# Packing the four expert numbers of a tile into one integer in a mixture-of-experts kernel

### Which function is being tuned?

```python
probs = softmax(einsum('bld,de->ble', xn, gate_w))
w, idx = top_k(probs, 2);  w = w / sum(w)
cw = sum(w[..., None] * one_hot(idx, E), axis=2)
h = gelu(einsum('bld,edh->eblh', xn, w1) + b1)
out_e = einsum('eblh,ehd->ebld', h, w2) + b2
return einsum('ble,ebld->bld', cw, out_e) + residual
```

### What does the change do?

- `tile_e` becomes one row of 18 packed numbers (four bits for each lane) and 72 single ones. VectorE compares one block to a partition (`block_cmp`, 128 x 7) and reduces that; two small TensorE products bring the 72 counts into one row, packed by `lane_place` (powers of 16) and single by the identity; VectorE copies the row as integers.
- TensorE, VectorE and ScalarE load one packed number (`experts_of`) and take the lanes out by shift and mask. SyncE still loads four single numbers for a tile.
- TensorE loads the number twice a tile, once for `up` and once for `down`, both ahead of `hidden`; before, each load stood at the head of its product.
- VectorE's loop is turned, so that a load comes first, then the weighing of the tile before, then the copies.
- The target rows and `slot_e` are computed after the first lane copies. Three small operations on `choice_1` become two and move from GpSimd to VectorE.

```diff
+        def experts_of(engine, j):
+            told = engine.value_load(tile_e[0:1, at(j, 1)], min_val=0, max_val=(E - 1) * ((1 << 4 * LANES) - 1) // 15)
+            return [(told >> (4 * b)) & (E - 1) for b in range(LANES)]
...
-            pool.wait_ge(place_ready, 1)
-            weigh(pool.tensor_tensor(choice_1[:, 1], slot_tile[:, 0], slot_tile[:, 1], ALU.subtract))
-            weigh(pool.tensor_scalar(choice_1[:, 1], choice_1[:, 1], 0.0, float(TOK), ALU.is_equal, ALU.mult))
-            weigh(pool.tensor_tensor(choice_1[:, 1], choice_1[:, 1], choice_1[:, 0], ALU.add))
...
+            pe.wait_ge(block_e_ready, 1)
+            pe.matmul(bank_k[0:1, 0:TILES], block_e[0:BLOCKS], lane_place[0:BLOCKS, :], start=True, stop=True)
+            pe.matmul(bank_k[0:1, TILES:TILES + BLOCKS], block_e[0:BLOCKS], ident[0:BLOCKS, 0:BLOCKS], start=True, stop=True).then_inc(packed, 1)
...
-            def up(j):
-                e = pe.value_load(tile_e[0:1, 0, at(j, 1)], min_val=0, max_val=E - 1)
+            def up(j, e):
...
-            def down(j):
-                e = pe.value_load(tile_e[0:1, 0, at(j, 1)], min_val=0, max_val=E - 1)
+            def down(j, e):
...
                     j = 2 * r + par
+                    down_e = experts_of(pe, j)[0]
+                    if more or par == 0:
+                        up_e = experts_of(pe, j + 1)[0]
                     hidden(j)
                     if more:
                         rows_transposed(j + 2, par, r + 1)
                     if more or par == 0:
-                        up(j + 1)
-                    down(j)
+                        up(j + 1, up_e)
+                    down(j, down_e)
...
+            link(dve.scalar_tensor_tensor(choice_1[:, 1], slot_tile[:, 0], 0.0, slot_tile[:, 1], ALU.add, ALU.is_equal))
+            dve.scalar_tensor_tensor(choice_1[:, 1], choice_1[:, 1], float(TOK), choice_1[:, 0],
+                                     ALU.mult, ALU.add).then_inc(tile_eq_ready, 1)
...
-            dve.tensor_tensor(block_cmp[:].rearrange("p b j e -> p (b j) e"),
-                              block_row[:].rearrange("p b j -> p (b j)").unsqueeze(2).to_broadcast([P, LANES * TILES, E - 1]),
-                              ends.to_broadcast([P, LANES * TILES, E - 1]), ALU.is_ge)
...
-            dve.tensor_copy(tile_e[:], block_f[:]).then_inc(tile_ready, 1)
+            link(dve.tensor_scalar(block_cmp[:], ends, block_start[:], None, ALU.is_le))
+            dve.tensor_reduce(block_e[:], block_cmp[:], AX.X, ALU.add).then_inc(block_e_ready, 1)
...
+            dve.wait_ge(packed, 1)
+            dve.tensor_copy(tile_e[:], bank_k[0:1, 0:TILES + BLOCKS]).then_inc(tile_ready, 1)
+
+            def targets():
...
+            def tile(j, par, round_, first=False):
+                others_ = round_ + par
+                experts = experts_of(dve, j + 2)
+                if not first:
+                    weighted(j - 1, 1 - par, others_ - 1)
+                keep_weight(j + 1, 1 - par, others_)
+                lane_weights(j + 2, 0, experts)
+                hidden(j + 1, 1 - par, others_)
+                rows_transposed(j + 2)
+                lane_weights(j + 2, 1, experts)
...
-            experts = lane_experts(0)
+            experts = experts_of(dve, 0)
             lane_weights(0, 0, experts)
+            targets()
             rows_transposed(0)
-            lane_weights(0, 1, experts)
+            experts = experts_of(dve, 1)
+            lane_weights(0, 1, experts_of(dve, 0))
             keep_weight(0, 0, 0)
-            experts = lane_experts(1)
             lane_weights(1, 0, experts)
...
-                experts = lane_experts(j)
+                experts = experts_of(act, j)
                 lane_weights(j, 0, experts)
                 gelus(j)
```

More of the change, by code:

```diff
@@ L271, in program @@
         unfilled = reuse(TILES)
[L273 to L280, removed]
+        block_start, lane_place = sb("block_start", [P, 1]), sb("lane_place", [P, TILES])
+        BLOCKS = LANES * TILES
+        block_cmp = reuse(E - 1)
+        block_e = reuse(1)
         slot_no = sb("slot_no", [P, TILES])
-        slot_cmp = in_kb(TILES, 0)
+        slot_cmp = picks[:].rearrange("p k t e -> p (k t e)")[:, 0:TILES * (E - 1)].rearrange("p (j e) -> p j e", e=E - 1)
         slot_e = reuse(TILES)
-        tile_e = sb("tile_e", [P, LANES, TILES], I32)
+        tile_e = sb("tile_e", [1, TILES + BLOCKS], I32)
         xg = reuse(2, ROW)
@@ L327, in program @@
         max_ready, exp_ready, oh_ready, rank_done = (sem(n) for n in ("max_ready", "exp_ready", "oh_ready", "rank_done"))
+        block_e_ready, packed = sem("block_e_ready"), sem("packed")
         tile_ready, cw_ready, source_ready = sem("tile_ready"), sem("cw_ready"), sem("source_ready")
@@ L345, in program @@
         late_logits = bank_s[1][:, 0:(T - EARLY) * E].rearrange("p (t e) -> p t e", e=E)
+        def experts_of(engine, j):
+            told = engine.value_load(tile_e[0:1, at(j, 1)], min_val=0, max_val=(E - 1) * ((1 << 4 * LANES) - 1) // 15)
+            return [(told >> (4 * b)) & (E - 1) for b in range(LANES)]
         block = stack.enter_context(nc.Block())
-        CONSTS, TABLES, HEADS_MADE = 18, 10 + LANES, 9
+        CONSTS, TABLES, HEADS_MADE = 18, 12 + LANES, 9
         @block.sync
@@ L397, in biases @@
             def biases(j, par):
-                experts = [sp.value_load(tile_e[0:1, b, at(j, 1)], min_val=0, max_val=E - 1) for b in range(LANES)]
+                experts = [sp.value_load(tile_e[0:1, at(LANES * j + TILES + b, 1)], min_val=0, max_val=E - 1) for b in range(LANES)]
                 after(sp, h_ready, 2 * (j - 1))
@@ L496, in tables @@
                                 allow_small_or_imprecise_dtypes=True))
+                table(pool.iota(block_start[:], pattern=[[0, 1]], base=0, channel_multiplier=BLOCK,
+                                allow_small_or_imprecise_dtypes=True))
+                table(pool.memset(lane_place[:], 0.0))
                 for b in range(LANES):
-                    table(pool.iota(block_row[:, b, :], pattern=[[P, TILES]], base=BLOCK * b, channel_multiplier=0,
-                                    allow_small_or_imprecise_dtypes=True))
+                    table(pool.affine_select(out=lane_place[:], in_=lane_place[:], compare_op=ALU.not_equal, fill=float(16 ** b),
+                                             base=-b, pattern=[[-LANES, TILES]], channel_multiplier=1))
                 table(pool.iota(slot_no[:], pattern=[[P, TILES]], base=0, channel_multiplier=1,
@@ L1092, in down @@
                     last.then_inc(down_done, 1)
+            first = experts_of(pe, 0)[0]
             rows_transposed(0, 0, 0)
-            up(0)
+            up(0, first)
             rows_transposed(1, 1, 0)
@@ L1435, in _ @@
                               slot_tile[:].rearrange("p k t -> p (k t)").unsqueeze(2).to_broadcast([P, N, TILES]),
-                              ALU.is_equal).then_inc(tile_eq_ready, 1)
+                              ALU.is_equal)
+            link(dve.scalar_tensor_tensor(choice_1[:, 1], slot_tile[:, 0], 0.0, slot_tile[:, 1], ALU.add, ALU.is_equal))
+            dve.scalar_tensor_tensor(choice_1[:, 1], choice_1[:, 1], float(TOK), choice_1[:, 0],
+                                     ALU.mult, ALU.add).then_inc(tile_eq_ready, 1)
             dve.wait_ge(place_ready, 1)
@@ L1441, in _ @@
                                   ALU.is_equal).then_inc(places_ready, 1)
-            ends = ends_from_0[:, 1:E].unsqueeze(1)
-            link(dve.tensor_tensor(slot_cmp[:], slot_no[:].unsqueeze(2).to_broadcast([P, TILES, E - 1]),
-                                   ends.to_broadcast([P, TILES, E - 1]), ALU.is_ge))
-            dve.tensor_tensor(block_cmp[:].rearrange("p b j e -> p (b j) e"),
-                              block_row[:].rearrange("p b j -> p (b j)").unsqueeze(2).to_broadcast([P, LANES * TILES, E - 1]),
-                              ends.to_broadcast([P, LANES * TILES, E - 1]), ALU.is_ge)
-            link(dve.tensor_reduce(slot_e[:], slot_cmp[:], AX.X, ALU.add))
-            link(dve.tensor_reduce(block_f[:].rearrange("p b j -> p (b j)"), block_cmp[:].rearrange("p b j e -> p (b j) e"),
-                                   AX.X, ALU.add))
-            dve.tensor_copy(tile_e[:], block_f[:]).then_inc(tile_ready, 1)
+            ends = ends_from_0[:, 1:E]
+            link(dve.tensor_scalar(block_cmp[:], ends, block_start[:], None, ALU.is_le))
+            dve.tensor_reduce(block_e[:], block_cmp[:], AX.X, ALU.add).then_inc(block_e_ready, 1)
             dve.wait_ge(inverse_done, 1)
@@ L1458, in _ @@
             dve.tensor_scalar(source_i[:], source_i[:], TOK - 1, None, ALU.bitwise_and).then_inc(source_ready, 1)
[L1459 to L1462, removed]
+            dve.wait_ge(packed, 1)
+            dve.tensor_copy(tile_e[:], bank_k[0:1, 0:TILES + BLOCKS]).then_inc(tile_ready, 1)
+            def targets():
```

(43 more changed lines are left out.)

### Where does the old version spend its time?

One profiled execution on the slowest core, in us unless ns is written; L12 is line 12 of the kernel. 1 busy time (PEld: TensorE's weight loads), 2 busy tenths in 40 slices (PEclk: granted clock), 3 DMA queues, 4 the chain that ended last, 5 costly groups with the idle time before them and its releaser, 6 DMA issues.

```text
span 366.6 us, 11228 instructions
## 1 busy us (share of the span) xinstructions
PE 292.4 (80%) x3606; PEld 179.5 (49%) x3607; DVE 251.8 (69%) x578; ACT 228.3 (62%) x385; POOL 174.8 (48%) x237
## 2 busy tenths in 40 slices
PE   2988879898887786387387999999999999998940
PEld 1775647676575554276122455444444444444520
DVE  2578937796879788857957767676767676767610
ACT  2335775767576778444171778877777777776850
POOL 5127545471828676725631254444444444443352
PEclk9999999999999999765588999999999999999996
DMA  8917049197094210002435244444444443443310
GB/s 228 249 41 232 17 144 288 50 315 267 4 301 160 71 46 4 0 2 73 161 103 129 60 113 108 101 99 101 99 101 99 101 101 100 101 98 88 85 12 1
DMA packets 31436, 40.81 MB, mean 111 GB/s; under 512 B 6886, under 2 KB 26476, under 8 KB 31404
## 3 DMA queue, kind: packets, MB, share of 16 engines
q1 hardware_dynamic: 14812, 19.06, 17.8%
q10 hardware_dynamic: 10544, 16.78, 13.8%
q0 software_dynamic: 6048, 4.55, 8.0%
HBM read 36.13 MB, written 6.85 MB: 117 GB/s over the span
## 4 chain that ended last, share of the span: by engine, by line
DVE 38%; PE 24%; issue 14%; DVEq 10%; ACT 6%; POOL 3%; DMA 2%; ACTq 1%; POOLq 1%; SPq 0%
DVEq L1475 7%; DVE arena L1482 6%; DVE probs L1471 5%; DVE xr L1482 4%; PE score_banks L1060 4%; PE bank_o L855 3%; ACT arena L1550 3%; PE bank_p L704 3%; PE score_banks L796 2%; PE bank_tr L704 2%; PE bank_o L1085 2%; DVE rmax L1146 2%; DVE probs L1153 2%; DVE wproj L1509 1%; DVE wproj L1506 1%
## 5 line engine op out<-in xcount | busy, mean ns | idle before, releaser
L1550 ACT ACTIVATE arena<-w_sb 128x1024 f32 x72 | 72.1, 1053 | 50.0 <-PE bank_o L1090 41.2
L688 POOL DMA_INDIRECT out<-wproj,target_i x36 | 57.8, 1607 | 85.4 <-DVE wproj L1499 43.9
L1482 DVE COPY arena<-w_sb 128x1024 f32 x72 | 47.6, 701 | 43.3 <-PE score_banks L1065 24.3
L1060 PE MATMUL score_banks<-w_sb,wproj 128*32 x144 | 66.7, 606 | 8.2 <-issue 6.4
L1085 PE MATMUL bank_o<-w_sb,pT 128*32 x288 | 65.3, 379 | 2.5 <-ACT x_sb L1550 1.4
L1065 PE MATMUL score_banks<-arena,wproj 128*32 128x512 f32 x288 | 66.8, 606 | 0.0
L1065 PE MATMUL score_banks<-xr,wproj 128*32 128x512 f32 x144 | 66.7, 607 | 0.0
L1090 PE MATMUL bank_o<-arena,pT 128*32 128x256 f32 x576 | 65.4, 379 | 0.0
L1090 PE MATMUL bank_o<-x_sb,pT 128*32 128x256 f32 x288 | 65.3, 379 | 0.0
L704 PE MATMUL bank_p<-ident,probs 128*128 128x128 f32 x272 | 41.7, 285 | 9.5 <-DVE probs L1471 4.1
L1085 PEld LDWEIGHTS bank_o<-w_sb,pT 128*32 128x32 f32 x288 | 31.5, 110 | 33.8 <-issue 13.2
(11 more groups left out here) (232 smaller groups left out, 631.9 us busy)
## 6 DMA issues: line engine op xcount, KB each, us to landing
w_sb<-in_L_ffn_w ACTq DMA_DIRECT2D x15, 1024.0 KB, 7.4
b_rows<-in_L_ffn_b SPq DMA_DIRECT2D x72, 128.0 KB, 2.5
ctx_sb<-in_L_ffn_b SPq DMA_DIRECT2D x72, 32.0 KB
ctx_sb<-in_ctx SPq DMA_DIRECT2D x16, 64.0 KB, 3.7
w_sb<-in_L_ffn_w SPq DMA_DIRECT2D x1, 1024.0 KB, 7.4
rows<-xr SPq DMA_DIRECT2D x1, 792.0 KB, 3.8
out<-x_sb SPq DMA_DIRECT2D x2, 384.0 KB, 2.7
x_sb<-in_x SPq DMA_DIRECT2D x1, 640.0 KB, 6.1
```

The source lines that it names most:

```text
L688: pool.indirect_dma_start(out_rows, bass.IndirectOffsetOnAxis(ap=target_i[:, k, j:j + 1], axis=0), y_sb[:, par, :], None, bounds_check=TOK ...
L1060: pe.matmul(bank_s[half][0:BLOCK, :], xgT[:, k, 0:BLOCK], w1_sb[:, at(e, 1), k, cols].rearrange("p e f -> p (e f)"), start=(k == 0), stop= ...
L1482: last = dve.tensor_copy(w1_lane[b - 1][:, :, cols], w1_sb[:, at(experts[b - 1], 1), :, cols].rearrange("p e k f -> p (e k) f"))
L1550: return act.activation(dst, src, ACT.Copy)
```

### How long did it take before?

| | before |
|---|---|
| median of 3 runs | 368.25 us (368.0 to 368.35) |
| profiled execution | 368.39 us, span 366.6 us |
| mean granted TensorE clock | 0.945 of full speed |
| busy: TensorE / VectorE / ScalarE / GpSimd | 80% / 69% / 62% / 48% of the span |
| chain that ended last: VectorE / TensorE / issue / VectorE's sequencer | 38% / 24% / 14% / 10% |

### Did it help?

New time over old: 0.986, so faster.

The kernel takes 364.81 us (median of 4 runs, 363.95 to 365.07) against 368.3 us before (368.0 to 370.47), a ratio of 0.986 with a 95% interval of 0.9826 to 0.9894. It is faster, by 3.5 us, a third of the forecast gain. The profiled execution took 364.9 us with a span of 361.4 us, 5.2 us less than the span before; the spans of the three other executions were 361.9 to 363.0 us. The 5.2 us of the spans and the 3.5 us of the times differ because 3.5 us of the profiled execution lie outside its span, against 1.8 us before; in the other three executions after it is 2.0 to 2.1 us.

A forecast was written before the change was run, and what follows sets the result against it. The expert loop, with VectorE and TensorE taking turns, was taken to bound the kernel's last half; 8 us there, 2 at the start and nearly 1 at the end made 11 off 368.25, about 357.5 us, 8 in 10 between 352 and 364.

The forecast's parts named there:

- 8 in the loop: Expert loop: a tile falls from 9.11 to a counted 8.6 us, 16 x 0.5 = 8 us over 16 tiles.
- 2 at its start: Start of the expert stage: shorter compare, no reduction, later target chain, two loads fewer; 2 us counted of some 4 us.
- 1 at its end: End of the kernel: nearly 1 us may come from ScalarE's shorter load.
- VectorE set the pace: Expert loop: VectorE and TensorE take turns; about 1.8 us leave VectorE's round, so it falls behind TensorE's.
- 2.73 us before the copies: VectorE ahead of its lane-weight copies: waits for no engine while its sequencer loads three expert numbers, some 0.9 us each.
- how many loads there are: VectorE's loop: one load a tile left, put ahead of the weighted sum; about 1.8 us leave its round.
- TensorE's loads, issued before the hidden transposes: Expert loop: if the last tile's products, still running, cover both loads, TensorE's 0.49 us goes too.
- the other side: TensorE's two loads stand bare before every hidden transpose: 10.3 us a tile, kernel about 384 us; slower by over 0.2%: 0.07.
- the 8.6 us forecast: Expert loop: a tile falls from 9.11 towards 8.5 us, counted as 8.6 us since decoding adds register work.
- the floor: TensorE between hidden transposes: 8.98 us, or 8.49 us without the 0.49 us before the up products.
- the 0.49 us before the up products: TensorE in each tile: 0.49 us lost to its own load, to be saved if the last tile's products cover its loads.

### Why was the prediction wrong?

**The main cause.** The change gains because VectorE's register loads moved to a place where they cost nothing, and loses over half of that because it also moved TensorE's loads to a place where they stand bare, that is, where the engine idles for them. From tile 1 to tile 16 of the 18 expert tiles, numbered from 0, the loop took 134.12 us before and 129.76 us after. With TensorE's loads put back at the heads of its products it took 124.00 us, and that kernel 360.91 us instead of 364.81; the noise of these two times overlaps, so the loop is what shows it. With only VectorE's loads moved and nothing packed, the loop again took 124.00 us and the kernel 357.57 us.

The forecast was 11 us: 8 in the loop, 2 at its start, 1 at its end. The spans of the two profiled executions, 366.6 and 361.4 us, differ by 5.2 us: 4.36 in the loop, 1.60 at its start, 0.12 at its end, 1.06 in the first tile that were not forecast, less 1.94 lost ahead of the expert stage.

**Right: VectorE set the pace, and its loads were to blame.** The prediction said that the loads stand bare on VectorE, 2.73 us before the copies, and that behind the change TensorE would set the pace. In the kernel before the loads start only when the weighing is over: the last small reduction starts at 279.35 us and the first load at 279.5 us. VectorE's timeline and its loads in that stretch of the kernel before:

```profile
279.09 0.23 DVE L1496 SCALAR_TENSOR_TENSOR wproj<-tile_no,wproj 128x8 f32<-128x8 f16 x1 [0.22 <-DVE wproj L1509]
279.35 0.16 DVE L1499 TENSOR_REDUCE wproj<-wproj 128x1 f32<-128x8 f32 x1
281.71 1.32 DVE L1482 COPY arena<-w_sb 128x1024 f32 x2 [2.20 <-PE score_banks L1065]
```

```profile
L1475 DVEq TENSOR_LOAD <-tile_e x3: 301/301/302, 279.5 to 280.9; - x3
L1475 DVEq SEQ_ASSERT  x3: 23/23/23, 280.0 to 281.4; - x3
```

The profile names a TensorE product for the 2.20 us, but the first half of the up products, for which these copies wait, was over by 279.4 us; the loads ended at 281.4 us. The small operations wait on each other by semaphores, and the loads came behind the last of these waits. At the new place the operations in front of the loads, the bias add and the copies, had been handed over and the engine was still working through them. The Trainium skill, "Perfetto Trace Analysis", section "Sequencer Loop", says that a sequencer pushes engine instructions into a queue and starts executing control instructions in its microcode. The trace agrees for the new place, where a load starts at 262.0 us under a bias add that runs from 261.85 us.

The turn of VectorE's loop moved along with the loads and was not tested apart. Its share can only be small: from tile 5 to tile 16 the steps before whose copies follow a turn took 9.14 to 9.38 us, the others 8.93 to 9.04 us, and both are far above 8.27 us.

**Wrong: how many loads there are.** The prediction let two of three loads go, at 0.9 us each, and so took 1.8 us out of VectorE's round; the place was its second reason. A load with its checks takes 0.7 us, not 0.9 us: the 2.73 us also hold 0.3 us at the turn of the loop, ahead of the first load. With three loads at the new place the loop took 129.78 us, against 129.76 us with one. Three loads need 2.0 us there (271.9 to 273.9 us) and are all covered. With VectorE's loads moved alone, all three are covered in tiles of 8.27 us. In the loop, packing gave VectorE nothing that the place had not already given.

**Wrong: that TensorE's loads, issued before the hidden transposes, would be covered.** This is the step that failed, and it was also the price named for the other side, put too high there. The loads begin 0.6 us before the start of the last down product where the loop turns, and 1.1 us before it in the other tile; the two together take 1.4 us (263.7 to 265.1 us). So a tile takes about 8.97 or 8.39 us instead of 8.27 us, 0.4 us too much on average. Put back at the heads of the products, the same two loads cost nothing, at the turn or elsewhere. The fully bare loads of the other side, 10.3 us a tile, did not occur. That the 8.65 us measured on average stand so near the 8.6 us forecast is luck: the forecast put the floor 0.22 us too high, and the bare loads cost 0.38 us where it allowed 0.1 us.

**Wrong: what the 0.49 us before the up products was.** The prediction booked it as the price of TensorE's load, to be saved. It was a consequence of VectorE's lateness: when VectorE is on time, the same load at the same place leaves no idle time. This could have been read in the kernel before, whose steps from tile 1 to tile 4 took 8.26 to 8.27 us each with these loads. There the load starts at 213.0 us, 0.5 us before the transposes in front of it (213.49 us); in the slow steps it starts at 276.5 us, 1.0 us after them (275.48 us). With VectorE's loads moved alone, all steps from tile 1 to tile 16 take 8.26 or 8.27 us. So the floor was 8.27 us, not 8.49 us, and TensorE's loads had nothing to give.

**Wrong: the number of tiles.** The prediction took 0.5 us off 16 tiles, 8 us. Only the 12 steps from tile 4 to tile 16 had been slow (109.32 us, 9.11 us each); they gave 5.72 us. The three steps from tile 1 to tile 4 had nothing to give and lost 1.36 us to TensorE's bare loads. Together that is 4.36 us of the 8; the missing 3.6 us are the larger part of what the sum lacked.

**Start and end.** The 2 us put down for the start came out as 1.60 us from the routing to the first hidden transposes, and this part comes from the changed routing and start as a whole: the kernel after and the two built on it (TensorE's loads put back; three single loads for VectorE) took 26.8 to 27.0 us there, the kernel with VectorE's loads moved alone 28.55 us, the kernel before 28.56 us. Which part of it gave most was not taken apart; among them is the wait for the stored rows, which stood ahead of all copies and now stands ahead of the third. The 1.06 us from tile 0 to tile 1 goes with TensorE's clock: before, the first four groups of up products of tile 1 ran at half the pace (starts 0.85 us apart, later 0.43 us; granted clock 0.83 between 195 and 205 us), after, none did (1.00). The runs do not show that the change brings this about: with TensorE's loads put back at the products the half pace was there (11.22 us), with VectorE's loads moved alone it was not (8.93 us). The 1 us for ScalarE's shorter load at the end did not come (27.25 and 27.13 us from the last but one tile's transposes to the end).

**What came on top: 1.94 us before the expert stage.** 0.43 us of it was added around 33 us and is shown in the three traces with the new tables, the kernel after and the two built on it. The longer tables push a GpSimd addition onto a VectorE product of one column. Timeline of the kernel after:

```profile
33.20 0.72 POOL L514 TENSOR_TENSOR x_sb<-x_sb,arena 128x256 f32<-128x256 f32 x1
...
33.37 0.57 DVE L1225 TENSOR_TENSOR qk_scale<-wscale 128x1 f32<-128x1 f32 x1
```

The same VectorE product took 0.13 us before, and 0.13 us in the kernel before with the new table operations added to the old ones, whose GpSimd addition came later, at 34.42 us. The Trainium skill, "SBUF — State Buffer", section "SBUF: two separate sides", says that VectorE, with two inputs from SBUF, and GpSimd share one pair of ports, which the first to come holds for its whole instruction; for two inputs from SBUF this is said only against a GpSimd operation that reads SBUF, as this addition does. The trace agrees: the product ends at 33.94 us, when the addition does (33.20 + 0.72 = 33.92 us).

Of the other 1.5 us, 1.0 fell in the first 16 us: TensorE's first transposes, which wait for a DMA, started at 7.25 instead of 6.75 us, and its products up to 16 us took 0.5 us longer. The last 0.5 us fell between 160 and 170 us, where the granted clock was 0.67 before and 0.50 after. Neither can be put down to the change. The kernel before with table operations added was 1.34 us late by 16 us, ahead of those operations, and the kernel with VectorE's loads moved alone, its front untouched, had 0.50 between 160 and 170 us as well and lost 1.04 us up to the residual add of the seventh token block, where these 1.94 us end. The two kernels built on the kernel after lost 3.28 and 2.79 us there. So this stretch moves by itself, and what the changed front costs in it beyond the 0.43 us stays open.

### What carries over to other kernels?

In this kernel a register load cost VectorE nothing where the instructions in front of it had been handed over and still ran, and its whole time where they ended in waits on the engine's own results. So first move the load, then count loads. Before a load on the busiest engine is moved, look for tiles in the trace that already run at that engine's floor: if the load is in them and no idle time is, it must stay where it is. And idle time on an engine that does not set the pace may only be the shadow of the other one's lateness; it should not be booked as a gain of its own.

### What did the runs show of the hardware that was not expected?

- Three register loads cost a tile of 9.1 us about 0.8 us at one place and nothing at another: the loop stood at 9.11 us a tile with them behind the weighing, and at 8.27 us with the same three, and the turn of VectorE's loop, behind the copies.
- Two loads of TensorE, 0.31 us each in the trace, occupy its sequencer for 1.4 us with their checks and address steps. They were hidden at the heads of products, with the products in front still queued, and showed 0.6 to 0.7 us of idle time at the turn of the loop when placed before the transposes.
- A one-column VectorE product of two inputs took 0.57 instead of 0.13 us when a GpSimd addition ran at that moment.
